# Another order of score, flip and projection steps in the attention part of a fused block kernel

**Profiler page.** The page is one execution under the profiler, slowest core; times in us unless marked ns, Lnnn a source line. Parts: engine busy times, 40 slices in busy tenths (PEclk is TensorE's granted clock), DMA queues, the critical chain, the costliest instruction groups (busy, mean ns, idle before and its releaser), DMA issues.

```text
span 91.4 us, 1707 instructions; the slowest of 8 cores (90.2 to 91.4 us)
## 1 busy us (share of the span) xinstructions
PE 82.0 (90%) x630; PEld 54.9 (60%) x630; DVE 66.1 (72%) x134; ACT 69.4 (76%) x95; POOL 26.3 (29%) x39
## 2 busy tenths in 40 slices
PE   3998899989999999999999998989999998999430
PEld 3765477648888887768688763735454544554110
DVE  2279686899677699779999995486791797355640
ACT  6006779999986877669799599994999999997000
POOL 7043659990018985020006930000000000000000
PEclk9999999999999999999999999999999999999998
DMA  1979899300004407897205065002323006302020
GB/s 39 216 176 329 254 348 336 141 0 0 0 7 115 118 0 241 88 265 74 25 7 230 0 255 204 0 0 97 129 81 160 7 0 245 100 0 68 7 58 13
DMA packets 13357, 10.13 MB, mean 111 GB/s; under 512 B 8736, under 2 KB 10912, under 8 KB 13088
## 3 DMA queue, kind: packets, MB, share of 16 engines
q1 hardware_dynamic: 13344, 9.97, 37.5%
HBM read 4.73 MB, written 1.05 MB: 63 GB/s over the span
## 4 chain that ended last, share of the span: by engine, by line
PE 50%; ACT 20%; DVE 15%; issue 4%; DMA 4%; POOL 2%; ACTq 0%; DVEq 0%; POOLq 0%
PE bank L747 31%; ACT probs L627 14%; PE bank L814 7%; DMA rows<-in_x 4%; PE bank L792 3%; ACT probs L583 3%; POOL rstd L226 2%; DVE up_lo L354 2%; PE bank L761 2%; PE bank L699 2%; DVE stats L298 2%; DVE hf L347 2%; DVE hf L437 1%; PE bank L826 1%; ACT L547 1%
## 5 line engine op out<-in xcount | busy, mean ns | idle before, releaser
L627 ACT ACTIVATE probs<-bank,shift 128x1024 f32<-128x1024 f32 x32 | 32.6, 1130 | 2.0 <-PE bank L792 2.0
L814 PE MATMUL bank<-probs,v_all 128*32 128x256 f32 x256 | 16.9, 384 | 1.0 <-DVE y_sum L467 0.4
L747 PE MATMUL bank<-up_hi,w_hi 128*128 128x512 f32 x32 | 13.0, 406 | 0.3 <-DVE up_lo L354 0.3
L747 PE MATMUL bank<-mid_hi,w_hi 128*128 128x512 f32 x32 | 12.9, 403 | 0.0
L747 PE MATMUL bank<-up_lo,w_hi 128*128 128x512 f32 x32 | 12.5, 392 | 0.0
L747 PE MATMUL bank<-mid_lo,w_hi 128*128 128x512 f32 x32 | 12.5, 391 | 0.0
L814 PEld LDWEIGHTS bank<-probs,v_all 128*32 128x32 f32 x256 | 7.1, 109 | 6.4 <-issue 1.4
L238 POOL CAST up_hi<-hf 128x512 fp32r<-128x512 f32 x7 | 5.3, 779 | 12.7 <-ACT hf L607 12.7
L607 ACT ACTIVATE bank<-bank,small 128x512 f32<-128x512 f32 x9 | 5.9, 658 | 2.9 <-PE bank L747 2.9
L428 DVE STREAM_TRANSPOSE rows<-q_parts 128x512 f32<-128x512 f32 x7 | 7.9, 1129 | 0.0
L437 DVE STREAM_TRANSPOSE hf<-bank 128x512 f32<-128x512 f32 x8 | 5.7, 711 | 3.0 <-PE bank L814 3.0
(11 more groups left out here) (83 smaller groups left out, 136.0 us busy)
## 6 DMA issues: line engine op xcount, KB each, us to landing
raw<-in_weights SPq DMA_DIRECT2D x2, 1024.0 KB, 10.0
mid_hi<-rows SPq DMA_DIRECT2D x4, 512.0 KB, 3.2
xn_lo<-rows SPq DMA_DIRECT2D x2, 512.0 KB, 4.7
rows<-in_x SPq DMA_DIRECT2D x2, 256.0 KB, 3.4
raw<-in_weights SPq DMA_DIRECT2D x2, 256.0 KB, 8.4
y_sum<-in_xT SPq DMA_DIRECT2D x1, 512.0 KB, 9.3
kept_queries<-q_full SPq DMA_DIRECT2D x2, 256.0 KB, 2.7
xn_hi<-rows SPq DMA_DIRECT2D x1, 512.0 KB, 3.2
```

Source lines behind the costliest of these rows:

```text
L627: nc.scalar.activation(probs[:, n % E_RING, half].rearrange("p g m -> p (g m)"), score_slot(2 * n + half).rearrange("p g n -> p (g n)"), A ...
L747: last = nc.tensor.matmul(hidden_bank(n), w_hi[:, at + i * HID:at + i * HID + P], h[:, u, i], start=(i == 0 and part == 0), stop=(i == KB ...
L814: last = nc.tensor.matmul(out, v_all[:, s, HALVES * g + h, c * HD:c * HD + QUAD], probs[:, n % E_RING, g // 2, g % 2, c * POS:(c + 1) * PO ...
```

**Starting point.**

| What | Value |
|---|---|
| time, median of 3 runs | 93.44 us (92.91 to 93.57) |
| profiled execution, its own time | 93.16 us |
| its span, slowest core (all cores 90.2 to 91.4) | 91.4 us |
| TensorE matmuls busy | 82.0 us, 90% |
| VectorE busy | 66.1 us, 72% |
| ScalarE busy | 69.4 us, 76% |
| GpSimd busy | 26.3 us, 29% |
| chain that ended last, by engine | PE 50%, ACT 20%, DVE 15% |

**Task.**

```python
xn = layernorm(x)                                  # x: 32 x 256 x 128, float32
# attention, 16 heads of 8; queries, keys and values are the same tensor
q = einsum('bse,oe->bso', xn, wq) + bq
qh = q.reshape(HEADS, b, s, hd)
attn = softmax(einsum('hbqd,hbkd->hbqk', qh, qh) / sqrt(emb))
out = einsum('hbqk,hbkd->hbqd', attn, qh).reshape(b, s, emb)
attention = einsum('bse,oe->bso', out, wu) + bu
# feed-forward, hidden width 512
h = silu(tlin(xn, w1, s1)) * tlin(xn, w2, s2)
h = gelu(tlin(h, h1, sh1)); h = gelu(tlin(h, h2, sh2))
return x + attention + tlin(h, w3, s3)
```

**Modification.** On TensorE, the scores of groups 5 to 9, the flips and projections of visits 0 to 5 and the weighted values get another order. On VectorE, the sum of a visit is put in front of the turning of queries and of the flag steps, and turning the outputs of visit 3 in front of the sum of visit 2. No step is added or dropped, and all waits stay with their steps.

```diff
@@ VectorE @@
             features_out(0)
             turn(5)
             add_attention(0)
-            for s in range(1, SUBS - 2):
-                turn_outputs(s)
-                if s == 3:
-                    read_worst()
-                features_out(s)
-                if s == 1:
-                    turn(6)
-                if s == 3:
-                    turn(7)
-                    raise_flag()
-                add_attention(s)
+            turn_outputs(1)
+            features_out(1)
+            add_attention(1)
+            turn(6)
+            turn_outputs(2)
+            features_out(2)
+            turn_outputs(3)
+            add_attention(2)
+            read_worst()
+            features_out(3)
+            turn(7)
+            add_attention(3)
+            raise_flag()
+            turn_outputs(4)
+            features_out(4)
+            add_attention(4)
+            turn_outputs(5)
+            features_out(5)
+            add_attention(5)
             turn_outputs(SUBS - 2)
@@ TensorE @@
+            def next_scores(n):
+                pe.wait_ge(sem["exp_done"], 2 * n - 1)
+                scores(n, (0, 1))
...
             scores(4, (0, 1))
             down(1)
+            next_scores(5)
             flip_outputs(0)
-            pe.wait_ge(sem["exp_done"], 9)
-            scores(5, (0, 1))
             weighted_values(2)
+            next_scores(6)
             project(0)
             weighted_values(3)
-            for n in range(6, GROUPS - 1):
-                s, h = divmod(n, HALVES)
-                pe.wait_ge(sem["exp_done"], 2 * n - 1)
-                scores(n, (0, 1))
-                weighted_values(n - 2)
-                if n == 10:
-                    flip_worst()
-                if h == 0:
-                    flip_outputs(s - 2)
-                if h == 1:
-                    project(s - 2)
+            next_scores(7)
+            weighted_values(4)
+            flip_outputs(1)
+            next_scores(8)
+            project(1)
+            weighted_values(5)
+            next_scores(9)
+            weighted_values(6)
+            weighted_values(7)
+            flip_outputs(2)
+            next_scores(10)
+            project(2)
+            next_scores(11)
+            flip_worst()
+            flip_outputs(3)
+            weighted_values(8)
+            project(3)
+            weighted_values(9)
+            next_scores(12)
+            weighted_values(10)
+            flip_outputs(4)
+            next_scores(13)
+            project(4)
+            weighted_values(11)
+            next_scores(14)
+            weighted_values(12)
+            flip_outputs(5)
             pe.wait_ge(sem["exp_done"], 2 * GROUPS - 3)
             scores(GROUPS - 1, (0, 1))
             project(SUBS - 3)
```

**Effect.** Run time stayed within half a per cent, down by 0.37%.

| | before | after |
|---|---|---|
| median of 20 runs | 93.41 us (92.91 to 93.70) | 93.06 us (92.58 to 93.30) |
| ratio, 95% interval | | 0.9963 (0.9947 to 0.9978) |
| span of the profiled execution | 91.4 us | 91.0 us |
| TensorE / VectorE / ScalarE busy | 82.0 / 66.1 / 69.4 us | 82.3 / 66.0 / 69.5 us |

The kernel became 0.37% faster, about 0.35 us; the busy times hardly moved, so the gain is in waits. The helpers of ScalarE and TensorE stand eight lines further down: the exponentials are now L635, scores L800, weighted values L822, flips L829, projections L834.

The account below looks back on a forecast made before the run. From 60 us on, ScalarE's exponentials were taken to bound the kernel. The terms -1.4 + 0.5 + 0.9 + 0.2 summed to +0.2 us, giving a forecast of 93.6 us, range 92.7 to 94.4.

Parts of the forecast that it names:

- 1.4 us gained by putting scores 5 and 6 further up: ScalarE, group 6: scores can start at 61.68 instead of 63.10 us, its exponential near 62.23 us; 1.4 us gained.
- the claim that both gaps would go: ScalarE's gaps of 0.17 and 1.20 us, waits for scores of groups 5 and 6, would be removed.
- About 0.5 us lost between scores 9 and 10: TensorE: two weighted values and a flip between these scores take 3.4 us; ScalarE idles about 0.5 us.
- 0.9 us lost between scores 11 and 12: TensorE: two flips, two weighted values and a projection between these scores take about 3.9 us; ScalarE idles 0.9 us.
- Another 0.2 us lost because a projection stands ahead of the weighted values of group 11: TensorE, group 11: a projection moved ahead of the weighted values leaves 0.2 us uncovered, added as loss.
- The way to a faster kernel that the prediction named: TensorE's small steps overlap more than their starts say, ScalarE's idles shrink to half, time falls to 92.7 us.

**Why the prediction was wrong.**

The prediction said 93.6 us, no change within 1%, with a sum of +0.2 us; the kernel went from 93.41 to 93.06 us, ratio 0.9963 (0.9947 to 0.9978). The time lies in the given range, but the direction of the sum was wrong.

The main cause of the measured outcome (TensorE makes the scores of one group after the other, and ScalarE takes two exponentials of each): the new order shortened ScalarE's waits for the scores of groups 5 and 6 from 1.58 to 0.15 us (start to start), and gave 1.17 us back as two new waits (0.30 us ahead of group 10, 0.87 us ahead of group 12), while a wait of 0.08 us ahead of group 13 fell away. The difference of 0.34 us is the gain; from the first of these exponentials to the end of the last it was 29.78 us before and 29.47 us after, and all eight cores agree within 0.05 us. From group 12 on, ScalarE runs eight exponentials without a gap (8.15 us), so the end follows these starts.

Step by step:

- 1.4 us gained by putting scores 5 and 6 further up: right, 1.43 us in the trace. The first exponential of group 6 started at 62.20 us, with 62.23 forecast. Only the claim that both gaps would go was too strong, as 0.15 us stayed ahead of group 5.
- About 0.5 us lost between scores 9 and 10: right in kind, too large; it was 0.30 us. Two weighted values back to back took 1.86 us by starts (67.83 to 69.69) and not the 2.08 us forecast.
- 0.9 us lost between scores 11 and 12: the size came out, 0.87 us, but by two errors that cancel. From the start of scores 11 to the exponential of group 12 it took 3.71 us (71.66 to 75.37) and not 3.9, and ScalarE had 2.84 us of released exponentials in hand (71.66 to 74.50) and not 3.03, as the first of the three had already begun. The forecast's own step times add up to 4.0 to 4.2 us, not 3.9.
- Another 0.2 us lost because a projection stands ahead of the weighted values of group 11: this step failed, and it gave the sum its wrong sign. The projection started right behind scores 13 (76.81 and 77.27 us) with its copy already done, and scores 14 came at 78.69 us, so that with 0.55 us to the exponential they were ready at 79.24, before ScalarE asked for them at 79.37. In place of a loss of 0.2 us stood a gain of 0.08 us at group 13; with this term alone put right the forecast sum is -0.08 us, and with the 0.30 us of the second step it is -0.28 us. The prediction had followed TensorE's delay alone and had not asked whether ScalarE felt it, nor what held scores 13 in the kernel before.

The way to a faster kernel that the prediction named, these idles shrunk to half, did not come either: of the 1.4 us forecast between scores 9 and 10 and between 11 and 12, 1.17 us were measured.

What held scores 13 was VectorE's work ahead of the flip of visit 4, which the prediction left out of its sum. In the kernel before, VectorE and TensorE ran these steps:

```profile
73.09 0.27 DVE L452 COPY o_feat<-bank 128x128 f32<-128x128 f32 x1
...
75.25 0.35 DVE L459 SCALAR_TENSOR_TENSOR y_sum<-bank,small,y_sum 128x128 f32<-128x128 f32 x1
75.52 0.71 DVE L437 STREAM_TRANSPOSE hf<-bank 128x512 f32<-128x512 f32 x1
```

```profile
75.75 1.07 PE L814 MATMUL bank<-probs,v_all 128*32 128x256 f32 x16 [0.38 <-DVE y_sum L459]
76.90 0.33 PE L821 MATMUL bank<-small,o_nat 128*128 128x128 f32 x1
77.16 0.51 PE L792 MATMUL bank<-mid_hi 32*128 32x256 f32 x8
```

The flip ran at 76.90 us and scores 13 at 77.16, just too late for ScalarE; after the change they ran at 76.55 and 76.81. VectorE's turning of visit 4's outputs started at 75.19 instead of 75.52 us. Of these 0.33 us, 0.30 stood already at its copy of visit 3 (72.79 instead of 73.09 us), so they come from the earlier flip of visit 3, which TensorE now makes ahead of the weighted values of group 8 and for which VectorE turns the outputs ahead of the sum of visit 2. The sum of visit 3 (the adding of its projected attention), now ahead of the flag steps, started at 74.55 instead of 75.25 us, and the weighted values of group 10 no longer waited for it. Had VectorE's order stayed, this would not have happened: with TensorE's new order alone, the flip of visit 3 waited 0.21 us for VectorE, scores 13 came at 77.29 us, the wait ahead of group 12 grew from 0.87 to 1.30 us and the last exponential ended 0.18 us later than before, at 29.96 us from the first. The median was 1.2% above that of the kernel before; what lies above these waits goes with a lower mean granted clock (0.963 to 0.968) on one or two cores in four of the six runs. With VectorE's new order alone the waits cost 2.18 us on a core whose clock stayed at 1.00 from 60 to 84 us, and the median, with lower clocks on other cores, was 97.4 us. So the gain belongs to neither part; each alone makes the kernel slower. Which of VectorE's moves is needed was not run apart.

The changed kernel is held by two chains at once, TensorE's through scores 12 and VectorE's through the flip of visit 4, and none of three edits at one place gave more of the 1.4 us. With the scores of group 12 moved ahead of the weighted values of group 9, their wait moved to group 13 (1.09 us, start to start), and the ratio to the kernel before was 0.9999. With half of the weighted values of group 9 left out it was 0.9974, and with VectorE's flag steps moved behind the outputs of visit 4 it was 0.9953; in neither did the last exponential end earlier, counted from the first of its run (29.46 and 29.47 us, as against 29.47). With both edits it ended at 29.03 us and the ratio was 0.9905 (0.9872 to 0.9937).

**What to carry to other kernels.**

When a wait of the limiting engine is removed by moving a step up, look for where the steps it overtook now stand, and compare at each place the work between two feeding steps with what the fed engine has in hand: here 3.71 us of work against 2.84 us in hand, a little less than three exponentials. A delay on the feeding engine counts only where it exceeds that. Before calling one chain the bound, ask which other engine releases the same step: two chains of equal length hide each other, and only shortening both shows it.

**What the runs showed of the hardware.**

TensorE's granted clock fell in the middle of a busy kernel. With VectorE's new order alone, TensorE stood still for 1.60 us ahead of 69.75 us on core 0, and then again for shorter times. The stretches of core 0 (columns: stretch, its length, busy us of each engine with the number of instructions, granted clock, DMA share, GB/s):

```profile
68.00:70.00 2.00, 0.40 (x5) 0.14 (x1) 1.63 (x4) 1.53 (x2) 0.00 (x0) 1.00 0.10 39
70.00:72.00 2.00, 2.00 (x27) 1.16 (x26) 0.70 (x2) 1.44 (x2) 0.00 (x0) 0.89 0.58 223
72.00:76.00 4.00, 3.59 (x31) 1.68 (x34) 1.22 (x5) 2.80 (x3) 0.00 (x0) 0.50 0.01 4
```

From 1.00 (2.4 GHz) it went to 0.50 (1.2 GHz); it was still 1.00 from 71.0 to 71.5 us, when TensorE was working again, and 0.55 from 71.5 to 72.0. At 0.50 a step of 16 weighted-value matmuls took 1.94 instead of 1.07 us. On core 1 TensorE stood still just as long (1.61 us) at the same step and the clock stayed at 1.00. The spans were 92.5 to 93.4 us on the cores with a mean clock of 0.98 or more, 94.5 to 95.1 us on the three cores at 0.948 to 0.961. Counted from the first exponential, the last one of core 0 ended at 34.02 us and that of core 1 at 31.96, so the lower clock cost about 2.06 us, about as much as the waits themselves.

The Trainium skill, in "TensorE: Matmul & The Clock Gate", section "What's actually happening", says that a monitor of TensorE's activity gates its clock and that the gate has two states, half and full rate; the trace agrees, with 1.00 and 0.50. It also says there that the monitor runs free of a kernel's start, so that the moment at which the clock changes varies. By that rule two cores with the same wait may differ, and cores 0 and 1 did, at 0.50 and 1.00 in the stretch from 72 to 76 us; that this is the reason is not shown by a run here.

For a reader of such cases: an order that makes TensorE wait can come with a cost beyond its waits, on some cores only, which the time of the slowest core then shows. That the waits bring the fall of the clock is suggested and not proven: all eight runs of this kernel have cores with a mean clock of 0.966 or less, and none of the 23 runs of the kernel before beside them has a core below 0.979. In the changed kernel the longest wait of TensorE between 60 and 84 us was 0.77 us and its clock stayed at 1.00 throughout that stretch.
